# Ternary stage: the first two tiles' layer norms between the copies of the turned weights, and two buffers for the turned x

### What is the reference?

```python
def _L1_ffn_ref(x, W_fc, W_proj):
    w1 = _ternary_weight(W_fc, GROUP)          # (1024, 256)
    h = jnp.einsum('bsd,hd->bsh', x, w1)
    h = jnp.square(jax.nn.relu(h))
    hn = _rms_norm(h)
    w2 = _ternary_weight(W_proj, GROUP)        # (256, 1024)
    return jnp.einsum('bsh,dh->bsd', hn, w2)
...
x = x + _L1_ffn_ref(_layernorm(x, axis=-1), L1_ffn_W_fc, L1_ffn_W_proj)
```

### Which lines change?

The weights' copies of VectorE are cut into three parts. Between them it computes the statistics of the tiles 0 and 1 and then applies their norms. TensorE turns the x of both tiles directly behind the weights' turns, ScalarE and VectorE take them out behind their last copies, and the pipelines leave these units out. The turned x has a PSUM tensor for each of two tiles, and `meanvar` and `rstd` have a column for each.

```diff
-        xt_ps = bank("xt_ps", [P, DK, P])
+        xt_ps = [bank(f"xt_ps{i}", [P, DK, P]) for i in range(2)]
...
-        meanvar = sb("meanvar", [P, 2])
+        meanvar = sb("meanvar", [P, 2, 2])
...
-        rstd = sb("rstd", [P, 1])
+        rstd = sb("rstd", [P, 2, 1])
...
+        EARLY = 2
+
+        def later(stage):
+
+            def run(u):
+                if not isinstance(u.j, int) or u.n >= EARLY:
+                    stage(u)
+            return run
...
                 def turn_x(u):
                     pe.wait_ge(xn_made, u.n + 1)
-                    wait(pe, xnt_lo, u.n)
+                    wait(pe, xnt_lo, u.n - 1)
                     for k in range(DK):
-                        mm = pe.transpose(xt_ps[:, k, :], xn[:, u.m, k * P:(k + 1) * P], ident[:])
+                        mm = pe.transpose(xt_ps[u.m][:, k, :], xn[:, u.m, k * P:(k + 1) * P], ident[:])
                     mm.then_inc(xnt_made, 1)
...
+                for n in range(EARLY):
+                    turn_x(Unit(n, n, 0))
                 turn_first()
-                pipeline(pe, TILES, 2, [(2, hidden), (1, turn_x), (4, output), (3, turn_h)], 3)
+                pipeline(pe, TILES, 2, [(2, hidden), (1, later(turn_x)), (4, output), (3, turn_h)], 3)
...
-                    act.copy(xnt[:, u.m, 0], xt_ps[:]).then_inc(xnt_hi, 1)
-
-                pipeline(act, TILES, 2, [(2, rectify), (1, x_high), (3, sum_squares), (3, h_high)], 3)
+                    act.copy(xnt[:, u.m, 0], xt_ps[u.m][:]).then_inc(xnt_hi, 1)
+
+                for n in range(EARLY):
+                    x_high(Unit(n, n, 0))
+                pipeline(act, TILES, 2, [(2, rectify), (1, later(x_high)), (3, sum_squares), (3, h_high)], 3)
...
                 def layer_norm(u):
                     dve.wait_ge(x_in_t[u.m], 16 * (u.j + 1))
+                    wait(dve, meanvar_made, u.n)
                     dve.bn_stats(stats[:], xt[:, u.m, :]).then_inc(stats_made, 1)
-                    wait(dve, xn_made, u.n)
+                    wait(dve, xn_made, u.n - 1)
                     dve.wait_ge(stats_made, u.n + 1)
                     stand(dve, passed)
-                    dve.bn_aggr(meanvar[:], stats[:]).then_inc(meanvar_made, 1)
+                    dve.bn_aggr(meanvar[:, u.m, :], stats[:]).then_inc(meanvar_made, 1)
...
-                turned_low(0, TURNS)
-                pipeline(dve, TILES, 2, [(0, layer_norm), (1, x_low), (0, layer_norm_apply), (4, add_residual),
+                turned_low(0, 2)
+                for n in range(EARLY):
+                    layer_norm(Unit(n, n, 0))
+                turned_low(2, 4)
+                for n in range(EARLY):
+                    layer_norm_apply(Unit(n, n, 0))
+                turned_low(4, TURNS)
+                for n in range(EARLY):
+                    x_low(Unit(n, n, 0))
+                pipeline(dve, TILES, 2, [(0, later(layer_norm)), (1, later(x_low)), (0, later(layer_norm_apply)), (4, add_residual),
                                          (3, h_low)], 3)
...
                 def layer_norm_root(u):
                     pool.wait_ge(meanvar_made, u.n + 1)
+                    wait(pool, rstd_made, u.n)
                     stand(pool, passed)
-                    pool.tensor_scalar(vareps[:], meanvar[:, 1:2], 1e-5, None, ALU.add).then_inc(vareps_made, 1)
+                    pool.tensor_scalar(vareps[:], meanvar[:, u.m, 1:2], 1e-5, None, ALU.add).then_inc(vareps_made, 1)
                     pool.wait_ge(vareps_made, u.n + 1)
-                    pool.tensor_tensor(rstd[:], vareps[:], minus_half[:], ALU.pow).then_inc(rstd_made, 1)
+                    pool.tensor_tensor(rstd[:, u.m, :], vareps[:], minus_half[:], ALU.pow).then_inc(rstd_made, 1)
```

More of the change, by code:

```diff
@@ L2186, in layer_norm_apply @@
                     wait(dve, xnt_made, u.n - 1)
-                    dve.tensor_scalar(xn[:, u.m, :], xt[:, u.m, :], meanvar[:, 0:1], rstd[:], ALU.subtract,
+                    dve.tensor_scalar(xn[:, u.m, :], xt[:, u.m, :], meanvar[:, u.m, 0:1], rstd[:, u.m, :], ALU.subtract,
                                       ALU.mult).then_inc(xn_made, 1)
@@ L2191, in x_low @@
                     dve.wait_ge(xnt_hi, u.n + 1)
-                    dve.tensor_tensor(xnt[:, u.m, 1], xt_ps[:], f32(xnt[:, u.m, 0]), ALU.subtract).then_inc(xnt_lo, 1)
+                    dve.tensor_tensor(xnt[:, u.m, 1], xt_ps[u.m][:], f32(xnt[:, u.m, 0]), ALU.subtract).then_inc(xnt_lo, 1)
                 def add_residual(u):
```

### What did one profiled run look like?

The page is one execution under the profiler, slowest core; times in us unless marked ns, Lnnn a source line. Parts: engine busy times, 40 slices in busy tenths (PEclk is TensorE's granted clock), DMA queues, the critical chain, the costliest instruction groups (busy, mean ns, idle before and its releaser), DMA issues. The chain is left out here.

```text
span 912.7 us, 21860 instructions
## 1 busy us (share of the span) xinstructions
PE 768.2 (84%) x6612; PEld 651.6 (71%) x6612; DVE 644.4 (71%) x1503; ACT 515.6 (56%) x1172; POOL 491.7 (54%) x730
## 2 busy tenths in 40 slices
PE   1687787538599996499999999999999999759997
PEld 1566666438387885378888888888888888657886
DVE  5489998537656773477887787878887777427884
ACT  2477777327368773156565555656555565316664
POOL 6157776540167793465555655555565643116654
PEclk9689999555589998599999999999999999878999
DMA  3721111068122332201011111111101100011221
GB/s 102 187 63 57 47 52 32 22 205 345 36 73 94 105 103 65 80 27 44 28 35 37 43 38 43 37 43 43 31 30 37 43 25 19 6 29 59 69 75 52
DMA packets 59296, 58.50 MB, mean 64 GB/s; under 512 B 14458, under 2 KB 55806, under 8 KB 58466
## 3 DMA queue, kind: packets, MB, share of 16 engines
q1 hardware_dynamic: 55826, 48.42, 16.7%
q0 software_dynamic: 3408, 9.31, 3.6%
HBM read 42.11 MB, written 15.60 MB: 63 GB/s over the span
## 5 line engine op out<-in xcount | busy, mean ns | idle before, releaser
L1942 POOL TENSOR_TENSOR w_rnorm<-w_ssq,minus_half 128x4 f32<-128x4 f32 x128 | 129.4, 1021 | 16.9 <-DVE w_ssq L1843 15.3
L1935 POOL TENSOR_TENSOR w_pn<-w_probs,w_rsums 128x256 f32<-128x256 f32 x64 | 39.3, 615 | 171.1 <-DVE w_rsums L1851 171.1
L1762 PE MATMUL w_o_ps<-w_weights,e_weights 128*128 128x256 f32 x768 | 109.4, 293 | 1.4 <-DVE e_weights L1867 1.4
L1713 PE MATMUL w_q_ps<-w_weights,w_xnt 128*128 128x512 f32 x384 | 103.3, 405 | 0.1
L1843 DVE TENSOR_REDUCE w_ssq<-w_squares 128x4 f32<-128x516 f32 x128 | 87.7, 688 | 19.1 <-ACT w_squares L1790 16.7
L1762 PEld LDWEIGHTS w_o_ps<-w_weights,e_weights 128*128 128x128 f32 x768 | 97.9, 194 | 1.6 <-DVE e_weights L1867 1.6
L1811 ACT CAST e_weights<-w_y_ps 128x512 fp32r<-128x512 f32 x64 | 37.7, 589 | 90.8 <-PE w_y_ps L1751 90.7
L1713 PEld LDWEIGHTS w_q_ps<-w_weights,w_xnt 128*128 128x128 f32 x384 | 72.6, 192 | 21.0 <-DVE w_qn L1859 3.7
L1867 DVE TENSOR_TENSOR e_weights<-w_y_ps,e_weights 128x512 fp32r<-128x512 f32 x64 | 44.1, 690 | 39.6 <-ACT e_weights L1811 39.1
L1706 PE MATMUL w_k_ps<-w_weights,w_cts 128*128 128x512 f32 x192 | 63.0, 437 | 4.8 <-DVE w_kn L1859 3.7
L1444 POOL DMA_INDIRECT e_xb<-normed_scratch,e_source x39 | 38.4, 984 | 47.6 <-DVE e_source L1328 35.6
(11 more groups left out here) (264 smaller groups left out, 2045.9 us busy)
## 6 DMA issues: line engine op xcount, KB each, us to landing
rows_scratch<-e_yb SPq DMA_DIRECT2D x39, 128.0 KB
n_xt<-in_x_dram SPq DMA_DIRECT2D x16, 128.0 KB, 2.7
n_xres<-in_x_dram SPq DMA_DIRECT2D x16, 128.0 KB, 2.1
x_scratch<-n_xres SPq DMA_DIRECT2D x16, 128.0 KB, 1.7
w_weights_raw<-in_w_wo_dram SPq DMA_DIRECT2D x1, 2048.0 KB, 13.8
w_weights_raw<-in_w_wq_dram SPq DMA_DIRECT2D x1, 2048.0 KB, 13.5
normed_scratch<-ternary SPq DMA_DIRECT2D x4, 512.0 KB, 12.7
w_xt<-x_scratch SPq DMA_DIRECT2D x16, 128.0 KB, 2.1
```

The lines of the kernel that those rows point to most:

```text
L1713: mm = pe.matmul(q_ps[:], xnt[:, a, k, :], wq[:, b, k, cols], start=(a + b + k == 0), stop=(b == 1 and k == DK - 1))
L1762: mm = pe.matmul(o_ps[:, 0:DIM], y[:, a, h, :], w.product(b, q * QUAD + h), start=(q + h + a + b == 0), stop=(q == NQ - 1 and h == QUAD - ...
L1942: pool.tensor_tensor(rnorm[:, i, :], ssq[:, i, :], minus_half[:].to_broadcast([P, QUAD]), ALU.pow).then_inc(rnorm_made, 1)
```

### What were the times without the change?

| quantity | value |
|---|---|
| median of three runs | 909.38 us (908.92 to 915.5) |
| profiled execution, its own time | 914.48 us |
| its span in the profile | 912.7 us |
| mean granted TensorE clock | 0.91 |
| busy share PE / DVE / ACT / POOL | 84% / 71% / 56% / 54% |

### Faster or slower?

The kernel now needs 0.58% less time.

The changed kernel took 905.25 us (median of 11 runs, 901.08 to 906.71), the kernel before beside it 909.7 us (11 runs, 904.74 to 915.5). The ratio is 0.9942, with a 95% interval of 0.992 to 0.9965: by this ratio 5.3 us less, 3.2 to 7.3 by the interval (the two medians alone differ by 4.45 us). The profiled execution took 901.08 us, its span is 899.4 us.

A forecast was written before the change was run, and what follows sets the result against it. Nothing is busy throughout in the stage's head; behind it TensorE nearly always is. 4.3 us from order plus 3.1 from the clock, less about 0.4, gave 7.0: 909.4 - 7.0 = 902.4 (905.1 if the clock falls); 902.6 taken, range 900.2 to 906.5.

The forecast's parts named there:

- Nearly all of the gain stays to the end: Behind the ternary stage's head TensorE is nearly always busy, so what the head gives back stays; the tail is untouched.
- The first product 3.06 us sooner: Stage head: norm off the path, turn, high copy and low part (1.58 us) remain; start at 814.80 instead of 817.86.
- The gap between the first two products closes, 1.41 us less 0.2: Second tile's x lies ready, closing the gap 821.64 to 823.05; some 0.2 us returns through the third tile's later x turn.
- 0.4 us on ReLU, square and ht: Stage head: with both first products at full speed these gate TensorE, taking about 0.4 off the clock's 3.1 us.
- the forecast had 4.3: Stage head: gain from the earlier first product and the closed gap, with every matmul as slow as before: 4.3 us.
- The clock: First two hidden products: if the clock holds through the shorter pause, both take 2.12 us, 3.1 us more gained.
- The way to slower: x lands late, VectorE holds back weight copies, 13 waits lengthen by 6.5 us: 911.6 us; slower by over 1%: 0.04.

### Why was the prediction right, and which terms were off?

**The outcome and its cause.** The change made the kernel 0.58% faster by the ratio of the runs, 5.3 us (medians 909.7 and 905.25 us). Two things made it. The first tile's norm no longer stands between the last weight copy and the first hidden product. And TensorE's pause of 3.06 us is gone, in whose last part the granted clock fell to half speed in the traces of the kernel before. Each was priced by filling TensorE's pauses with idle transposes, whose results nothing reads. In the kernel before, with no norm moved, this took 2.7 us off the time (0.7 to 4.8), and in its trace the last stage ended 102.84 us after its first weight turn in place of 106.11: 3.27 us for the clock. With the pauses filled in both kernels, the norms early took 2.6 us more off the median (907.55 to 904.96 us), and in the traces the stage ended 3.43 us sooner (99.41 against 102.84). The changed kernel itself ended at 99.27 us, so the traces differ by 6.84 us in all.

**Nearly all of the gain stays to the end: right.** At the third tile's product the two traces were 7.21 us apart, at the end 6.84. With every norm in its old place, but the second buffer, the columns and the added waits kept, the time was unchanged (ratio 1.0005, 0.9988 to 1.0022). The part from the fourth product to the end took 79.80 to 79.90 us in the four traces with the old tile loop and 80.11 to 80.22 in the four with the new one. So the second buffer and the waits gave nothing and cost some 0.3 us. Which of them does was not tried.

**The first product 3.06 us sooner: right in size where the weight turns run slow, with a path that was not the one that ended last.** The forecast had the product start when the last weight turn and, behind it, the x turn, the high copy and the low part (1.58 us) were done. With the pauses filled and the weight turns slow in both kernels, the shift was 3.11 us. But in the changed kernel VectorE ended last. The first tile's x was turned at 805.45 us and copied high at 805.87; its low part had to stand behind VectorE's weight copies, which ended at 807.30, and the product started at 807.78, 2.16 us after the last weight turn. With the pause filled and the weight turns slow it was 1.23 us after it. So the agreement with 3.06 is in part luck. Where the weight turns ran faster, the first product came at 7.65 us in the changed kernel and at 9.41 and 9.74 us in two kernels with the old order (the kernel before with its first pause filled; the new buffers alone): the order brought only 1.8 to 2.1 us there.

**The gap between the first two products closes, 1.41 us less 0.2: wrong.** This was to be the second tile's share, and the term failed. In the trace with only the first tile normalised early, the stage ended at 99.71 us, against 99.27 with both: the second tile is worth 0.44 us, and at the third product it was worth nothing (14.09 against 14.26). Over the runs, one early tile took 3.8 us off (ratio 0.9958, 0.9935 to 0.9981) and two took 5.3, which cannot be told apart. The second tile's statistics, its norm and a wait of 0.47 us for Pool's root stand in front of weight copies on VectorE, and the first product starts 1.1 us later (7.65 against 6.52); and with the two products back to back the next ones wait, 0.51 us for the square and 0.75 us for the third tile's low half. The gap was moved, not closed. The forecast had put 0.4 us on ReLU, square and ht, which then gate TensorE. So the order is worth 3.43 us in the traces with slow weight turns, where the forecast had 4.3, or 3.9 after those 0.4. With the faster weight turns, the 1.8 to 2.1 us at the first product in place of 3.11 make it 2.1 to 2.4 us, an estimate.

**The clock: right in mechanism, and in size for the traced execution only.** The forecast had 3.1 us for two products at full speed; the trace with filled pauses gives 3.27. But it was read from one execution as if all were like it. The kernel with the old order and the new buffers had, in its trace, the same waits to 0.01 us and yet ended at 103.01 us rather than 106.11, for the clock had risen sooner, fell later and was away for a shorter stretch: its first two products took 3.12 and 2.13 us in place of 3.78 and 3.59. If some executions of the kernel before are of that kind, the gain in them is 103.01 - 99.27 = 3.7 us instead of 6.8, or 3.3 without the 0.4 us that the new tile loop takes longer, and the measured 5.3 lies between. How often each kind occurs was not measured, so that this is why the gain fell short is argued and not shown; the interval of the measured gain, 3.2 to 7.3 us, also holds 6.8.

The Trainium skill, page "TensorE: Matmul & The Clock Gate", section "What's actually happening", describes such a scatter: the number of slow matmuls differs from run to run of one kernel, since the monitor that sets the clock runs freely and does not start with the kernel. The traces here agree: where the first 24 blocks were issued alike, the second eight took 1.52 us or 1.92 us.

**The way to slower: it did not come.** The forecast's worst case was that x lands late, VectorE, in order behind it, holds back the weight copies, and the added waits lengthen TensorE's waits for the low halves of ht. VectorE took the first statistics straight behind its first copy, at 802.72 us in the changed kernel's trace, so x had landed by then. The waits for the low halves of ht grew from 5.0 us in 13 places to 5.4 in 14, not by 6.5 us.

**The sum.** 902.6 us was forecast, in a range of 900.2 to 906.5, and 905.25 was measured. The direction, the range and the two causes were right. The forecast gain of 6.8 us was above the measured 5.3 (3.2 to 7.3); the second tile's term was too high by the traces, and the clock and the first product were taken at what one execution with slow weight turns gives.

### What carries over to other kernels?

Where an engine has a queue of work that is ready and a short chain through other engines hangs behind it, put the first links of the chain between the ready pieces: here the norm of one tile, a pause of 3.06 us for TensorE, went off the path, and the second tile, in front of the same copies, brought only 0.44 us more in the traces. Then ask which engine's queue ends last in the new order, here VectorE's and no longer TensorE's. A pause of TensorE can cost its own length and what the clock does in it or after it; filling the pause with idle transposes prices the clock without moving anything. One trace shows one course of the clock, so such a price needs the runs beside it. Compare stages from a mark of their own: half of the 13.3 us between these two spans lay ahead of the changed stage.

### What did the runs show of the hardware?

- Around the same pause of 3.06 us the clock took different courses. In the kernel before it fell some 0.2 us before the pause ended (granted clock 0.74 in the mean from 815.59 to 816.59 us, the pause's end at 816.28) and was at half speed for both first products (3.78 and 3.59 us). With the same waits and other buffers it held through the pause and fell about 0.8 us into the first product (granted clock 0.77 in the mean from 812.79 to 813.79 us, the product from 812.53; 3.12 us), and the second product ran at full speed (2.13 us).
- Pauses of about 1 us were followed by either speed. After two of them, 1.09 and 0.92 us, behind 18 added transposes, the clock fell some 0.2 us into the product (3.65 us); after pauses of 1.02 and 0.95 us in the kernel with one early tile and of 1.18 us in the changed kernel it held (2.10, 2.13, and 4.04 for two). These are one trace each, and that the pauses decided it is not shown.
- The speed of the weight turns (the transposes of the ternary weights, ahead of the first product) differed between executions as well: the last eight blocks took 1.49 us in one trace of the kernel before, 1.04 us in the kernel with its first pause filled, whose instructions up to there are the same. In the old order the first product moved with that (11.27 or 9.41 us after the first weight turn), in the new one hardly (7.65 with faster turns, 7.85 with slow ones).
